# Columns of the first pairs loaded at once, four row buffers and batched statistics in the opening stage, and one more slot of whole tiles

**Profile.** The page is one execution under the profiler, slowest core; times in us unless marked ns, Lnnn a source line. Parts: engine busy times, 40 slices in busy tenths (PEclk is TensorE's granted clock), DMA queues, the critical chain, the costliest instruction groups (busy, mean ns, idle before and its releaser), DMA issues.

```text
span 935.1 us, 20327 instructions
## 1 busy us (share of the span) xinstructions
PE 820.1 (88%) x5010; PEld 717.0 (77%) x5010; DVE 530.3 (57%) x2113; ACT 531.4 (57%) x1086; POOL 418.2 (45%) x481
## 2 busy tenths in 40 slices
PE   2543349999999999999999999999999999799993
PEld 1432238888888888888888888888888888688882
DVE  3654646666666666666666666666666654333331
ACT  3655516666666666666666666666666654334431
POOL 4644533444444444444444444444444445423332
PEclk9565559999999999999999999999999999999998
DMA  9433444676677776777777777777767677667763
GB/s 372 157 132 118 136 151 114 177 175 169 181 177 176 182 180 178 180 183 181 182 178 183 176 182 180 182 181 181 182 168 177 157 180 177 159 180 158 165 160 67
DMA packets 78080, 160.70 MB, mean 172 GB/s; under 512 B 10258, under 2 KB 45076, under 8 KB 76820
## 3 DMA queue, kind: packets, MB, share of 16 engines
q1 hardware_dynamic: 51236, 115.94, 42.3%
q0 software_dynamic: 25584, 35.08, 21.1%
q10 hardware_dynamic: 1152, 8.39, 2.2%
HBM read 111.46 MB, written 49.00 MB: 172 GB/s over the span
## 4 chain that ended last, share of the span: by engine, by line
PE 67%; DMA 10%; ACT 8%; issue 5%; DVE 5%; POOL 2%; SPq 2%; ACTq 0%; POOLq 0%; DVEq 0%
PE gate L1179 6%; PE ybank L1203 6%; PE ybank L1199 6%; PE ybank L1198 6%; PE gate L1180 6%; PE gate L1181 6%; PE up L1179 5%; PE up L1181 5%; PE up L1180 5%; DMA out<-yt,idw 5%; PE hx L1188 5%; PE z L1114 3%; PE hx L1164 3%; PE routing L1145 2%; POOL sorted_rows L482 2%
## 5 line engine op out<-in xcount | busy, mean ns | idle before, releaser
L469 POOL DMA_INDIRECT out<-yt,idw x135 | 213.0, 1578 | 401.6 <-ACT yt L639 263.8
L929 DVE TENSOR_TENSOR h<-h,up 128x512 f32<-128x512 f32 x135 | 92.8, 687 | 202.4 <-ACT h L626 197.0
L626 ACT ACTIVATE h<-gate 128x512 f32<-128x512 f32 x135 | 80.8, 599 | 189.4 <-PE hx L1188 185.8
L482 POOL DMA_INDIRECT sorted_rows<-rows,pos x128 | 128.6, 1004 | 48.2 <-issue 40.5
L1198 PE MATMUL ybank<-down_hi,ht 128*128 x540 | 145.2, 302 | 1.6 <-DVE ht L933 1.6
L1199 PE MATMUL ybank<-down_hi,ht 128*128 x540 | 134.0, 281 | 0.0
L631 ACT ACTIVATE ht<-hx 128x512 fp32r<-128x512 f32 x135 | 80.6, 597 | 89.8 <-PE ybank L1203 89.8
L1179 PE MATMUL gate<-gate_up_hi,xg_t 128*128 x270 | 122.3, 453 | 9.0 <-ACT h L626 6.8
L933 DVE TENSOR_TENSOR ht<-hx,ht 128x512 fp32r<-128x512 f32 x135 | 92.8, 688 | 38.3 <-ACT ht L631 36.7
L1180 PE MATMUL gate<-gate_up_lo,xg_t 128*128 x270 | 107.0, 396 | 0.0
L1181 PE MATMUL gate<-gate_up_hi,xg_t 128*128 x270 | 106.9, 396 | 0.0
(11 more groups left out here) (148 smaller groups left out, 1593.6 us busy)
## 6 DMA issues: line engine op xcount, KB each, us to landing
dlo<-down_low SPq DMA_DIRECT2D x135, 512.0 KB, 4.2
xg<-sorted_rows SPq DMA_DIRECT2D x135, 132.5 KB, 2.7
gate_up_raw<-gate_up_in ACTq DMA_DIRECT2D x8, 1024.0 KB, 14.6
x<-x_in SPq DMA_DIRECT2D x32, 256.0 KB, 4.2
out<-x SPq DMA_DIRECT2D x32, 256.0 KB, 4.9
down_raw<-down_in SPq DMA_DIRECT2D x8, 512.0 KB, 4.4
down_low<-dlo SPq DMA_DIRECT2D x8, 512.0 KB, 3.4
out<-yt,idw POOLq DMA_INDIRECT x135, 4.0
```

Of the source, the lines that this page charges most:

```text
L469: eng.indirect_dma_start(out, bass.IndirectOffsetOnAxis(idw[:, k % 8, 0:1].bitcast(u32), 0), yt[:, k % 2], None, compute_op=ALU.add).then_ ...
L482: eng.indirect_dma_start(sorted_rows, bass.IndirectOffsetOnAxis(pos[:, p % 2, k, c:c + 1], 0), rows[:, p % 2, c, :], None).then_inc(scatte ...
L626: A.activation(h[:], gate, ACT.Silu).then_inc(act_done, 1)
L929: V.tensor_tensor(h[:], h[:], up, ALU.mult).then_inc(h_done, 1)
```

**Starting point.**

| what | value |
|---|---|
| median time, 3 runs | 936.97 us (936.56 to 937.40) |
| profiled execution: its time, its span | 937.15 us, 935.1 us |
| TensorE busy, share of the span | 820.1 us, 88% |
| VectorE, ScalarE, GpSimd busy | 57%, 57%, 45% |
| TensorE busy in 20 us from 40, 60, 80, 100 | 9.99, 8.13, 10.20, 5.69 us |
| VectorE busy in the same stretches | 12.16, 9.62, 11.50, 11.93 us |
| granted clock in these four, and from 140 to 815 us | 0.59, and 1.00 |
| TensorE busy from 140 to 160, from 160 to 200 | 19.36 of 20, 38.95 of 40 us |
| TensorE busy from 805 to 815, clock 1.00 | 5.69 of 10 us |
| first gate product of tile 0 starts | 133.04 us |
| last VectorE instruction of slot 4's first part ends, statistics of the next start | 107.0 us, 114.67 us |

**Computes.**

```python
xn = layernorm(x)                                    # over 256
delta = softplus(xn @ W1.T + b1); Bm = xn @ W2.T + b2; Cm = xn @ W3.T + b3   # 256, 16, 16 wide
x = x + xn * delta * sum(Bm * Cm, axis=-1)
xn2 = layernorm(x)
probs = softmax(xn2 @ router)                        # 8 experts
weights, indices = top_k(probs, 2); weights = softmax(weights)
for each chosen expert e:                            # up, gating: 256 x 512; down: 512 x 256
    x += weight_e * ((silu(xn2 @ gating_e) * (xn2 @ up_e)) @ down_e)
```

**Change tried.** SyncE's queue now issues all loads, in the order x pair 0, biases and weights, x pairs 1 and 2, gate and up of expert 0, x pairs 3 to 6, and then the other weights; ScalarE issued the gate and up loads before. The columns of pairs 0 to 4 get buffers of their own, four of them in the room of the last expert's high weights; pairs 2 and 3 get rows buffers of their own. The first statistics of pairs 0 to 6 are made ahead in batches of one, two and four pairs. GpSimd makes the low weights in eighths. The order of instructions in slots -1 to 5 is another one on every engine, and the first two tiles are loaded in slot 5. There is one slot more: 120 tiles are taken as whole ones and 15 at the end, and the eight writes of padding are issued two at a time in slots 33 and 34.

```diff
-SLOTS = PAIRS + 3
+SLOTS = PAIRS + 4
 SLOT_TILES = TURNS * (SLOTS - FROM)
 REST = TILES - SLOT_TILES
 ALL_PAIRS = range(PAIRS)
+EARLY = FROM + 1
+HELD = 5
+PIECES = 8
+BATCHES = ((0, 1), (1, 3), (3, EARLY))
...
+    at[0] = start - 4 * GU
+    x_early = place("x_early", [P, HELD - 1, G, D], f32)
+    assert at[0] == start
     gate_up_lo = place("gate_up_lo", [P, E, GU], f32r)
...
+    x_last = place("x_last", [P, G, D], f32)
+    assert at[0] == ht_at
     xn_odd = place("xn_odd", [P, G, D], f32)
     xt_odd = place("xt_odd", [P, G, DC, P], f32)
     sp_odd = place("sp_odd", [P, G, D], f32)
-    assert at[0] == end
+    assert at[0] == h_at
+    rows_early = place("rows_early", [P, G, ROW], f32)
...
-        def split_in(s):
-
-            gate_ups = {-1: (0, 1)}.get(s, (s + 2,) if s >= 0 else ())
-            downs = {4: (4, 5), 5: (6, 7)}.get(s, (s,) if s >= 0 else ())
-            return gate_ups, downs
+        def x_of(p):
+
+            return x_early[:, p] if p < HELD - 1 else x_last[:] if p == HELD - 1 else x[:, p % 3]
+
+        def rows_of(p):
+
+            return xg[:] if p == 2 else rows_early[:] if p == 3 else rows[:, p % 2]
+
+        gate_ups_in = {-1: (0, 1), 0: (2, 3, 4), 1: (5,), 2: (6,), 4: (7,)}
+        downs_in = {-1: (0, 1), 1: (2, 3), 2: (4,), 3: (5,), 4: (6,), 5: (7,)}
+        lows_in = {0: (0, 1), 1: (2,), 2: (3,), 3: (4,), 4: (5,), 5: (6, 7)}
...
+        def x_in_place(p):
+            return (early_in[p], 16) if p < HELD else (x_loaded[p % 3], 16 * ((p - HELD) // 3 + 1))
+
+        def x2_out(p):
+            return (early_stored[p], 16) if p < HELD else (x2_stored[p % 3], 16 * ((p - HELD) // 3 + 1))
+
+        def rows_free(p):
+
+            if p < 2:
+                return None
+            return (dummies, 32) if p == 2 else (bz_lo, 2) if p == 3 else landed(p - 4 if p < FROM else p - 2)
...
                 load_x(1)
                 load_x(2)
+                load_gate_up(0)
+                for p in range(3, EARLY):
+                    load_x(p)
+                load_gate_up(1)
                 load_down(0)
                 load_down(1)
                 eng.wait_ge(pad_row, 2)
                 eng.dma_start(sorted_rows[DUMMY:DUMMY + P, :], pad).then_inc(dummies, 16)
                 eng.dma_start(out[DUMP:DUMP + P, :], pad[:, 0:D]).then_inc(dummies, 16)
+                for e in range(2, E):
+                    load_gate_up(e)
+                load_x(EARLY)
...
-                    if t is None and s >= 0:
-                        if i == 0 and 1 <= s < FROM:
-                            load_down(s + 1 if s < FROM - 1 else E - 1)
-                        if i == 2 and s >= 4:
-                            store_down(split_in(s)[1][0])
-                        if i == 3:
-                            store_down(split_in(s)[1][-1])
-                        if i == 3 and s == 4:
-                            load_down(6)
-                    if s == SLOTS - 2 and i == 3:
+                    if s == PAIRS + 1 and i == 3:
                         eng.wait_ge(dummies, 32)
-                        pads(0, E // 2)
-                    if s == SLOTS - 1 and i == 0:
-                        pads(E // 2, E)
-
-                for s in range(-2, FROM):
-                    for i in range(TURNS):
-                        slot(s, i, None)
-                for k in range(3):
-                    load_tile(k)
+                        pads(0, 2)
+                    if s == PAIRS + 2 and i < 3:
+                        pads(2 * i + 2, 2 * i + 4)
+
+                for s in range(FROM):
+                    if s == FROM - 1:
+                        load_tile(0)
+                        load_tile(1)
+                    for e in lows_in[s]:
+                        store_down(e)
+                    store_x2(s)
+                    for e in lows_in[s]:
+                        if e + 2 < E:
+                            load_down(e + 2)
+                load_tile(2)
                 for i in range(2):
...
                 def lower_weights(e):
-                    for part in range(4):
-                        cols = slice(part * GU // 4, (part + 1) * GU // 4)
-                        eng.wait_ge(gu_hi, 2 * e + part // 2 + 1)
+                    for part in range(PIECES):
+                        cols = slice(part * GU // PIECES, (part + 1) * GU // PIECES)
+                        eng.wait_ge(gu_hi, 2 * e + part // (PIECES // 2) + 1)
                         eng.tensor_tensor(gate_up_lo[:, e, cols], gate_up_raw[:, e, cols],
                                           gate_up_hi[:, e, cols].bitcast(f32), ALU.subtract).then_inc(gu_lo, 1)
...
-                    if t is None and i == 0:
-                        for e in split_in(s)[0]:
-                            lower_weights(e)
...
-                for s in range(-2, FROM):
-                    for i in range(TURNS):
-                        slot(s, i, None)
+                for s in range(-1, FROM):
+                    if s >= 2:
+                        number(s - 2)
+                        scatter(s - 2, 0)
+                        scatter(s - 2, 1)
+                    for e in gate_ups_in.get(s, ()):
+                        lower_weights(e)
+                wait_apart(*landed(3))
                 keep(0)
...
-                for e in range(E):
-                    eng.dma_start(gate_up_raw[:, e], gate_up_in[e]).then_inc(raw_in[e], 16)
...
+                def rsqrt_early(batch):
+                    w = slice(*BATCHES[batch])
+                    eng.wait_ge(stats_e_done, batch + 1)
+                    own.mark(A.activation(rstd_e[:, w], mv_e[:, w, :, 1], ACT.Ln, bias=EPS))
+                    own.wait()
+                    A.activation(y0_e[:, w], rstd_e[:, w], ACT.Exp, scale=-0.5).then_inc(rs1, 1)
...
-                    gate_ups, downs = split_in(s)
-                    if enters:
-                        eng.wait_ge(stats1, s + 2)
-                        rsqrt(0, rs1)
+                    gate_ups, downs = gate_ups_in.get(s, ()), downs_in.get(s, ())
+                    early_downs = downs[0:1] if s in (1, FROM - 1) else ()
                     if second:
                         eng.wait_ge(stats2, s)
                         rsqrt(1, rs2)
+                    norm_x(s)
                     if third:
                         exp_logits(s)
-                    if enters:
-                        norm_x(s)
+                    if second:
+                        norm_x2(s)
+                    if third:
+                        exp_gap(s)
+                    if s >= 1:
+                        for e in gate_ups[0:1]:
+                            split_gate_up(e, 0)
+                    for e in early_downs:
+                        split_down(e)
                     if first:
                         made = softplus_1(s)
                         made = softplus_2(s, made)
                         softplus_3(s, made)
                     if second:
-                        norm_x2(s)
-                    if third:
-                        exp_gap(s)
-                    if enters:
-                        copy_xt1(s)
+                        copy_xt2(s)
+                    copy_xt1(s)
+                    if s == -1:
+                        rsqrt_early(1)
                     for e in gate_ups:
-                        split_gate_up(e, 0)
+                        if s < 1 or e != gate_ups[0]:
+                            split_gate_up(e, 0)
                         split_gate_up(e, 1)
-                    if second:
-                        copy_xt2(s)
-                    for e in downs:
+                        if s == -1 and e == gate_ups[0]:
+                            rsqrt_early(2)
+                    for e in downs[len(early_downs):]:
...
+                rsqrt_early(0)
+                for s in range(-1, FROM):
                     fill(s)
-                A.preload_act_table_set("silu_and_others")
                 eng.wait_ge(x2_done, FROM)
                 high_x(0)
+                eng.wait_ge(*x2_out(HELD - 1))
                 high_x(1)
+                A.preload_act_table_set("silu_and_others")
+                eng.wait_ge(*landed(3))
                 silu(0)
...
+                def measure_early(p):
+                    eng.wait_ge(*x_in_place(p))
+                    for c in range(G):
+                        last = V.bn_stats(stats_e[:, p, c], x_of(p)[:, c])
+                    mark(last)
+
+                def aggregate_early(batch):
+                    own.wait()
+                    for p in range(*BATCHES[batch]):
+                        for c in range(G):
+                            last = V.bn_aggr(mv_e[:, p, c], stats_e[:, p, c])
+                    last.then_inc(stats_e_done, 1)
+
+                def refine_early(batch):
+                    w = slice(*BATCHES[batch])
+                    eng.wait_ge(rs1, batch + 1)
```

(150 more changed lines are left out.)

43 lines of the change are left out of this document (23 added, 20 removed).

**Predicted.** TensorE was taken to bound the kernel from 133.04 us on, with waiting before that in a ring of each slot. 937 less 38 (opening stage) less 8 (end) gave 891 us, range 879 to 906.

**After the run.** Run time went down by 3.4%.

The changed kernel takes 903.65 us, median of 4 runs (901.59 to 911.09; a fifth took 906.63), against 937.18 us; the ratio is 0.9657, with a 95% interval of 0.9608 to 0.9706. That is 33.5 us less, inside the range of 879 to 906, where 46 had been forecast. The execution that was profiled is the slowest of them, 911.09 us, its span 909.0 us; a total read from its trace alone would be 26 us.

The account below looks back on a forecast made before the run.

Parts of the forecast that it names:

- the opening stage: Before the first gate product at 133.04 us, where TensorE waits: slots, start and early tile loading together save about 38 us.
- the end: Tile 116 waits for padding issued until 812 us; one more slot of whole tiles frees 8 us (6.5 idle, 1.5 half clock).
- The ring: Each early slot: scatter landing, rows write, column load, statistics, gating, placing, next scatter; cutting it saves 8 us in slots 3 to 5 each.
- The hand-over to the tiles: After the last early slot, tile 0 is loaded at 126 us; loading it earlier takes off 5 us.
- the start: Router lands at 13.0 us behind weight loads, pair 0's softplus starts at 24.60; loads in one queue take 7 us off.

Follow-up runs that it names:

- three kernels with the old end: Kernel before (937.18 us), kernel before with early placing (931.96), and changed kernel with 116 whole tiles, 19 at the end, padding in slots 33 and 34 (907.88).
- six with the new end: Changed kernel with two rows buffers, columns by slot, both, both plus late placing, late placing alone, or GpSimd's row cut: 900.75 to 920.16 us.

**Why the prediction was right, and where its sum was off.**

**The cause.** The kernel became faster because the tile stream starts sooner: the first gate product moved from 133.04 to 104.93 us, 28.1 of the 33.5 us. The remaining 5.4 us fit the new end, which is worth 5.6 by the traces. The forecast of 46 us (38 from the opening stage, 8 from the end) had the direction and both places, and overstated the sum by 12.5: 10 in the opening stage, 2.5 at the end. Its range of 879 to 906 held the 903.65 with 2.4 us to spare, and one of the five executions (911.09) lay outside.

**The ring was the limit, and it is cut.** The prediction took 8 us off each of slots 3 to 5, because a rows buffer, the column's load behind it and the statistics no longer wait for a scatter. From residual to residual these slots went from 58.6 to 36.6 us, 7.3 each. But the ring was cut twice, by the buffers and by placing earlier on VectorE (the step that works out where a pair's rows go, for which their scatter waits). With both the extra rows buffers and the early column loads undone, the first gate product came only 5.5 us later (110.46 us). With VectorE's placing moved back behind the gating as well, it came at 121.35 us, and with the placing alone moved back and the buffers kept, at 107.24 us. So the buffers are enough without the early placing, 25.8 of the 28.1 us, and this part of the prediction is right; placing ahead of the gating does most of it too. Either step gives 11 to 14 us where the other is missing, and 2 to 6 where it is present. The prediction hadn't counted the new order at all.

All this was measured inside the new order of the other engines. With buffers, early columns and early placing all undone, slots 3 to 5 still took 50.8 us and not 58.6; what gives these 7.8 us wasn't separated. In the old kernel the early placing alone gave 4.9 us, and the trace shows GpSimd making weights ahead of its scatters there. The old kernel with the buffers alone, or with GpSimd's order alone, wasn't run.

**The hand-over to the tiles was sized too small.** 5 us were predicted for loading tile 0 in slot 5. From the last slot's residual to the first gate product it took 14.02 us and takes 6.56: 7.5 us.

**The term that failed is the start.** Seven us were predicted there, and about 2 in slots 1 and 2. The residual of slot 2 came 1.3 us later than before: 10 us were missing, as much as the whole opening stage fell short (38 - 28); the hand-over's 2.5 us, predicted too low, and the ring's 2, predicted too high, cancel, which is luck. Three things stand in the way, and only the third was taken out by a run for it. ScalarE splits weights and waits for a batch of statistics before pair 0's softplus, at 22.93 us though its product was there at 15.4 us; with the columns loaded and measured slot by slot it began at 18.25, but slot 2 came no sooner. In slot 1 ScalarE waited 4.15 us for down weight 2, whose load SyncE issued only at 36.22 us: it waited for a store of low weights issued at 22.48, which took 13.7 us to land behind the loads of the gate and up weights. And one VectorE subtraction of 1.22 us took 9.48, standing until GpSimd's row of 40 differences was over. With that row cut by 8 pieces it took 2.84 us, slot 2 started 6.2 us sooner and the first gate product 3.4 us sooner. The prediction saw that GpSimd's differences slow VectorE, but priced it at one piece per small instruction.

The Trainium skill, SBUF — State Buffer, section "Who interferes with whom", says that a VectorE instruction with two SBUF inputs contends with a GpSimd instruction that reads SBUF, that the port pair which they share is an exclusive lock, and that the order of issue decides who blocks. The trace agrees that this subtraction (two SBUF inputs) is held. If the lock changed hands after each GpSimd instruction, it would be held for one piece of 0.73 us; here it stood through about eleven.

**The end gave 5 to 6 of its 8 us.** 8 us were predicted from the padding, which tile 116 no longer waits for. In the profiled execution the tiles did win 7.1 us at that place: the gaps of 7.68 and 10.85 us between silus became 6.58 and 4.86. From the first gate product to the end, three kernels with the old end took 801.0 to 802.1 us and six with the new end 794.0 to 797.2, 5.6 us less on average. Only the profiled execution of the change, the slowest of its five, took 804.1. In it 21 of 24 late adds wait for the one before, about 5.0 us a link against 4.85 us of a tile, two later gaps of over 6 us stand between silus, and the last silu is followed by 24.5 us in place of 20.7. With plain stores in place of the last 27 adds the changed kernel took 8 us less by the ratios, the last silu was followed by 15.9 us, and neither gap was there. So the adds can hold up the new end, and set the stretch after the last silu in either kernel; that they took back a gain in the median execution isn't shown.

**Open.** Why the subtraction at 41 us stood through the whole row, while others at 21 us took only 1.5 us each beside the same row, wasn't settled. In the kernel before, where GpSimd's pieces were twice as wide, one took 1.22 us in the middle of a row; whether the width is the reason wasn't tried. No cause is shown for the 2.5 us missing at the end, nor for about 2 us of slow drift in the tile stream of the profiled execution.

**What to carry to other kernels.**

Before you price a cut ring, list every edge that could cut it: here buffers and instruction order were substitutes, and of 28.1 us, undoing the one showed 5.5 and undoing the other 2.3. An earlier start is worth only what the next wait lets through: look for a long unbroken row on an engine that shares something with the critical one, and break it up or move it. Before you explain a loss from one profile, see where that execution stands among the runs: the slowest one here shows an end that none of the other profiled kernels has.

**What the runs showed of the hardware.**

- A VectorE subtraction of 128x1024 with both inputs in SBUF, 1.22 us alone, took 8.58 to 10.62 us in the changed kernel and in seven of its variants, where it met in slot 1 GpSimd's row of subtractions without a gap, and ended 1.1 us after the row. It wasn't held so in every such meeting. From 21 us on two took 1.5 us each, and two GpSimd pieces 1.71 in place of 0.73. In the kernel before one took 1.22 us, and a GpSimd piece 2.24 in place of 1.27. With the placing late two took 1.75 and 1.82 us at 92 us.
- Small VectorE instructions with two SBUF inputs took 0.65 us beside pieces of 0.73 us, and 1.19 us beside pieces of 1.27 us, in place of 0.16.
- An indexed add of 128 rows, chained to the one before, took 4.4 to 6.4 us a link in the profiled execution of the change; a plain store of the same tile in its place let the chain keep up with 4.85 us a tile. After the last silu it took 20.5 to 24.5 us with adds and 15.9 with stores.
